# An early-fusion kernel on one core: a third of the scan's drive moved between engines, the performer merged across batches, and three smaller reorderings

### What is the reference?

```python
h = image_embedding(x)                                  # 4 x 512 rows
h = concatenate([h, mamba(x_txt)])                      # 4 x 128 rows, 2 blocks, 16 states
h = h + performer(layernorm(h))                         # 12 heads, 64 random features
h = h + attention(...);  h = h + top2_experts(...)
h = h + delta_attention(layernorm(h))
h = h + top1_experts(...)

# a Mamba block
xr, res = split(rmsnorm(x) @ in_proj_w)
xr = silu(conv4(xr) + conv_b)
dt, Bm, Cm = split(xr @ x_proj_w)
delta = softplus(dt @ dt_proj_w + dt_proj_b)
state = scan(exp(delta * A) * state + delta * Bm * xr)  # along time, for 16 states
y = sum_n(state_n * Cm_n) + xr * D
out = (y * silu(res)) @ out_proj_w

# performer: qp, kp = relu(q @ f) + eps, relu(k @ f) + eps
# out = qp @ (kp.T @ v) / (qp @ sum(kp))

# delta attention, chunks of the sequence
T = inverse(I + tril(k_beta @ k.T, -1))                 # one small system per chunk and head
S = S + k.T @ (T @ v - (T @ k_beta) @ S)                # in order of the chunks
# beside it: two depthwise FIR filters of v (3 and 7 taps), an identity path,
# softmax weights over the paths, gates
```

### What was edited?

In the text part du times B is made for two of the three blocks by DVE in PSUM; for the last block ACT copies the row of B to SBUF, POOL multiplies, and ACT copies the product into PSUM. PE adds a state's read product two states later instead of one. The softplus chain, the convolution's start and the closing addition work per block of 512 columns or per half. The performer's hardware loop is unrolled, and the norm, the turning and the projections of q and k of batch b+1 stand among the work of batch b. In the routing the counts of batch b come ahead of the logits of batch b+1. In the delta stage ACT copies the dot products out of PSUM, DVE masks them per run, and the first run's systems are solved as soon as its own 20 chunks are stored. The last batch's filters in the mixing stage come ahead of its shares and own paths.

```diff
@@ text_embedding: gpsimd, vector @@
+                def last_drive(l, n):
+                    at = l * STATES + n + 1
+                    pool.wait_ge(b_ready, at)
+                    if n >= 2:
+                        pool.wait_ge(part_placed, at - 2)
+                    nc.gpsimd.tensor_tensor(part_drive[:, n % 2, :], du[:, LAST, :], b_row[:, n % 2, :], ALU.mult).then_inc(part_made, 1)
+
                 for l in range(LAYERS):
+                    pool.wait_ge(du_ready, l + 1)
+                    last_drive(l, 0)
                     for n in range(STATES):
                         at = l * STATES + n + 1
+                        if n + 1 < STATES:
+                            last_drive(l, n + 1)
                         pool.wait_ge(scanned, at + 2)
                         pool.wait_ge(read_free, at)
                         pool.wait_ge(c_ready, at)
...
                     for f in range(FT):
+                        dve.wait_ge(xz_taken, l * 2 * FT + f + 1)
...
                     nc.vector.tensor_copy(xdbl[:, :], bank[0:XD, XDB, :]).then_inc(xd_ready, 1)
+                    for f in range(FT):
+                        dve.wait_ge(dt_psum, l * FT + f + 1)
+                        nc.vector.tensor_scalar(raw_delta[:, f, :], bank[:, DT + f, :], par[:, f, DT_B:DT_B + 1], None, ALU.add).then_inc(z_ready, 1)
...
+                    dve.wait_ge(z_ready, l * FT + FT)
+                    own.count(nc.vector.tensor_scalar(delta[:, :, :], raw_delta[:, :, :], 0.0, None, ALU.max))
+                        dve.wait_ge(e_ready, l * FT + f + 1)
+                        nc.vector.tensor_scalar(w[:, f, :], e[:, f, :], 1.0, None, ALU.add).then_inc(w_ready, 1)
+                    for f in range(FT):
+                        dve.wait_ge(w_ready, l * FT + f + 1)
+                        own.step(nc.vector.scalar_tensor_tensor(lost[:, f, :], w[:, f, :], -1.0, e[:, f, :], ALU.add, ALU.subtract))
+                        own.count(nc.vector.tensor_tensor(delta[:, f, :], delta[:, f, :], lost[:, f, :], ALU.subtract))
+                    own.wait()
                     dve.wait_ge(u_ready, l * FT + FT)
-                    own.step(nc.vector.tensor_tensor(du[:, :, :], delta[:, :, :], u[:, :, :], ALU.mult))
+                    for f in range(FT):
+                        dve.wait_ge(ln_ready, l * FT + f + 1)
+                        own.step(nc.vector.tensor_tensor(delta[:, f, :], delta[:, f, :], ln_w[:, f, :], ALU.add))
+                        nc.vector.tensor_scalar(capped_delta[:, f, :], delta[:, f, :], MAX_DELTA, None, ALU.min).then_inc(capped, 1)
+                        product = nc.vector.tensor_tensor(du[:, f, :], delta[:, f, :], u[:, f, :], ALU.mult)
+                        if f < LAST:
+                            own.count(product)
+                    own.wait()
+                    own.announce(product, du_ready, l + 1)

                     for n in range(STATES):
                         at = l * STATES + n + 1
                         dve.wait_ge(bc_psum, at)
-                        own.announce(nc.vector.tensor_tensor(drive, du[:, :, :], wide(bank[:, BN, :]), ALU.mult), driven, at)
+                        dve.wait_ge(b_ready, at)
+                        own.announce(nc.vector.tensor_tensor(drive[:, 0:LAST, :], du[:, 0:LAST, :], wide(bank[:, BN, :], LAST), ALU.mult), driven, at)
+                        dve.wait_ge(part_placed, at)
                         dve.wait_ge(decay_ready, at)
                         dve.wait_ge(read_ready, at)
                         own.announce(nc.vector.tensor_tensor_scan(state[:, n % 2, :, :].rearrange("p f n -> p (f n)"),
...
+                    for two in range(B // 2):
+                        dve.wait_ge(out_psum, l * (B // 2) + two + 1)
+                        for b in range(two * 2, two * 2 + 2):
+                            x = h[:, b * TB + TB - 1, :]
+                            nc.vector.tensor_tensor(x, x, bank[:, OUT + two, (b % 2) * C:(b % 2 + 1) * C], ALU.add).then_inc(x_ready, 1)
+                        dve.wait_ge(x_ready, l * B + two * 2 + 3)
+                        if l + 1 < LAYERS:
+                            for b in range(two * 2, two * 2 + 2):
+                                square(b)
@@ text_embedding: scalar @@
+                    for f in range(FT):
+                        act.wait_ge(z_ready, l * FT + f + 1)
+                        own.step(nc.scalar.activation(e[:, f, :], raw_delta[:, f, :], ACT.Abs))
+                        nc.scalar.activation(e[:, f, :], e[:, f, :], ACT.Exp, scale=-1.0).then_inc(e_ready, 1)
+                    for f in range(FT):
+                        act.wait_ge(w_ready, l * FT + f + 1)
+                        nc.scalar.activation(ln_w[:, f, :], w[:, f, :], ACT.Ln).then_inc(ln_ready, 1)
+                    act.wait_ge(capped, l * FT + FT)
+
...
+                    def copy_b(n):
+                        act.wait_ge(b_psum, l * STATES + n + 1)
+                        nc.scalar.activation(b_row[:, n % 2, :], bank[:, BN, :], ACT.Copy).then_inc(b_ready, 1)
+
+                    def copy_c(n):
                         act.wait_ge(bc_psum, l * STATES + n + 1)
                         act.wait_ge(read_ready, l * STATES + n + 1)
                         nc.scalar.activation(c_row[:, n % 2, :], bank[:, CN, :], ACT.Copy).then_inc(c_ready, 1)
+
+                    def place_last(n):
+                        act.wait_ge(part_made, l * STATES + n + 1)
+                        act.wait_ge(scanned, l * STATES + n + 2)
+                        nc.scalar.activation(drive[:, LAST, :], part_drive[:, n % 2, :], ACT.Copy).then_inc(part_placed, 1)
+
+                    copy_b(0)
+                    decays(0)
+                    for n in range(STATES):
+                        place_last(n)
+                        copy_c(n)
+                        if n + 1 < STATES:
+                            copy_b(n + 1)
+                            decays(n + 1)
@@ text_embedding: tensor @@
-                        ins = nc.tensor.matmul(bank[:, DT + f, :], dt_w[COPIED:, f * P:(f + 1) * P], xdbl[COPIED:, :], start=True, stop=True)
-                    ins.then_inc(dt_psum, 1)
+                        nc.tensor.matmul(bank[:, DT + f, :], dt_w[COPIED:, f * P:(f + 1) * P], xdbl[COPIED:, :], start=True, stop=True).then_inc(dt_psum, 1)
                     pe.wait_ge(stack_ready, l * 2 + 2)
-                    pe.wait_ge(ln_ready, l + 1)
...
                             pe.wait_ge(driven, at)
-                        nc.tensor.matmul(bank[:, BN, :], words.pick16[:, n, :], stack[:, :], start=True, stop=True)
+                            pe.wait_ge(b_ready, at)
+                        nc.tensor.matmul(bank[:, BN, :], words.pick16[:, n, :], stack[:, :], start=True, stop=True).then_inc(b_psum, 1)
                         if n > 0:
                             pe.wait_ge(c_ready, at)
                         nc.tensor.matmul(bank[:, CN, :], words.pick16[:, STATES + n, :], stack[:, :], start=True, stop=True).then_inc(bc_psum, 1)
-                    def add_read(n):
+                    def add_read(n, blocks):
                         pe.wait_ge(read_ready, l * STATES + n + 3)
-                        for f in range(FT):
+                        for f in blocks:
                             ins = nc.tensor.matmul(bank[:, Y + f, :], ident[:, :], read[:, n % 2, f, :], start=(n == 0), stop=(n == STATES - 1))
-                        ins.then_inc(read_free, 1)
+                        if LAST in blocks:
+                            ins.then_inc(read_free, 1)

                     b_and_c(0)
                     for n in range(STATES):
+                        if n > 1:
+                            add_read(n - 2, range(LAST))
                         if n + 1 < STATES:
                             b_and_c(n + 1)
-                        if n > 0:
-                            add_read(n - 1)
-                    add_read(STATES - 1)
+                        if n > 1:
+                            add_read(n - 2, (LAST,))
+                    for n in (STATES - 2, STATES - 1):
+                        add_read(n, range(FT))
...
+                        if b % 2 == 1:
+                            ins.then_inc(out_psum, 1)
@@ performer: vector @@
+                def normed(b, s):
+                    if s == 0:
+                        dve.wait_ge(z.rstd_ready, b + 1)
+                        if b >= 1:
+                            dve.wait_ge(z.psum_ready, b)
...
+                        if ahead:
+                            moment(b + 1, s)
+                    if ahead:
+                        variances(b + 1)
...
                                                               ALU.max, ALU.add))
+                        if ahead and j >= 1:
+                            normed(b + 1, j - 1)
...
-                    norm_rows(nc, dve, own, z, lambda s: h[:, following(b) * TB + s, :], b + 1)
...
+                    if ahead:
```

(122 more changed lines are left out.)

169 lines of the change are left out of this document (77 added, 92 removed).

### Where does the old version spend its time?

One profiled execution on the slowest core, in us unless ns is written; L12 is line 12 of the kernel. 1 busy time (PEld: TensorE's weight loads), 2 busy tenths in 40 slices (PEclk: granted clock), 3 DMA queues, 4 the chain that ended last, 5 costly groups with the idle time before them and its releaser, 6 DMA issues. The chain is left out here.

```text
span 2288.8 us, 49569 instructions
## 1 busy us (share of the span) xinstructions
PE 1787.3 (78%) x19310; PEld 1385.9 (61%) x19311; DVE 1308.7 (57%) x2913; ACT 880.2 (38%) x1817; POOL 400.8 (18%) x396
## 2 busy tenths in 40 slices
PE   8999956656688857999996299965884659965895
PEld 8999932312477744344445299963663659964794
DVE  6565559679455565878756322224876665547232
ACT  6565535254000024477773033324441224411342
POOL 0000005326100020000002422230000435513121
PEclk9999978879799978799996599987887555575897
DMA  5110000000000014012206211122110330006112
GB/s 169 38 35 11 9 13 0 0 0 0 1 1 0 0 34 130 21 36 53 43 11 259 71 49 52 52 76 66 18 30 5 69 70 0 0 15 252 44 48 92
DMA packets 115085, 107.34 MB, mean 47 GB/s; under 512 B 53091, under 2 KB 104352, under 8 KB 114338
## 3 DMA queue, kind: packets, MB, share of 16 engines
q1 hardware_dynamic: 107970, 92.18, 14.6%
q0 software_dynamic: 6720, 13.80, 1.8%
q10 hardware_dynamic: 288, 0.00, 0.0%
HBM read 78.78 MB, written 34.67 MB: 50 GB/s over the span
## 5 line engine op out<-in xcount | busy, mean ns | idle before, releaser
L374 PE MATMUL img_out<-img_w,img_feat 128*128 128x192 f32 x1728 | 283.3, 328 | 12.4 <-ACT img_feat L352 9.1
L374 PEld LDWEIGHTS img_out<-img_w,img_feat 128*128 128x128 f32 x1728 | 282.7, 191 | 12.3 <-ACT img_feat L352 8.8
L1271 DVE TENSOR_REDUCE att_peak<-att_bank 128x1 f32<-128x512 f32 x240 | 153.1, 684 | 39.5 <-PE att_bank L1378 38.0
L1325 ACT ACTIVATE att_probs<-att_bank 128x512 f32<-128x512 f32 x240 | 131.9, 609 | 70.6 <-PE att_bank L1390 70.4
L297 DVE SCALAR_TENSOR_TENSOR img_rest<-img_x,img_back,img_whole 128x1024 f32<-128x1024 f32 x60 | 77.0, 1283 | 118.3 <-ACT img_whole L339 118.3
L448 POOL TENSOR_TENSOR txt_read<-txt_state,txt_c_row 128x1536 f32<-128x1536 f32 x32 | 110.0, 3436 | 166.0 <-DVE txt_state L516 166.0
L1378 PE MATMUL att_bank<-values_k,values_q 96*128 96x512 bf16 x480 | 123.7, 323 | 8.2 <-DVEq L1264 6.4
L615 PE MATMUL txt_bank<-txt_read,all_ident 128*128 128x512 f32 x192 | 102.9, 677 | 33.5 <-POOL txt_read L448 33.5
L1390 PE MATMUL att_bank<-values_q,values_k 99*128 99x512 bf16 x480 | 113.8, 303 | 1.9 <-ACT att_probs L1325 1.0
L516 DVE TENSOR_TENSOR_SCAN txt_state<-txt_decay,txt_bank 128x1536 f32<-128x1536 f32 x32 | 107.3, 3353 | 1.1
L1938 PE MATMUL moe_slots_bank<-moe_w,moe_slots_hT 128*128 x576 | 101.8, 327 | 0.7 <-DVE moe_slots_y L1874 0.7
(11 more groups left out here) (463 smaller groups left out, 4081.9 us busy)
## 6 DMA issues: line engine op xcount, KB each, us to landing
moe_w<-in_moe_w SPq DMA_DIRECT2D x16, 576.0 KB
ffn_w<-in_ffn_w SPq DMA_DIRECT2D x16, 576.0 KB
qk_rows<-qk_parts SPq DMA_DIRECT2D x8, 720.0 KB, 5.8
values_q<-qk_rows SPq DMA_DIRECT2D x72, 80.0 KB, 2.7
values_k<-qk_rows SPq DMA_DIRECT2D x72, 80.0 KB, 3.1
img_x<-in_x SPq DMA_DIRECT2D x20, 256.0 KB, 2.9
moe_x_rows<-in_moe_blank SPq DMA_DIRECT2D x1, 4632.0 KB, 17.9
moe_slots_x<-moe_x_rows SPq DMA_DIRECT2D x48, 96.5 KB, 1.9
```

Source lines behind the costliest of these rows:

```text
L374: ins = nc.tensor.matmul(out[:, t, 0:C], feat[:, g % RING, part, t * P:(t + 1) * P], w[:, k, :], start=(k == 0), stop=(k == KTILES - 1))
L1271: ring.take(nc.vector.tensor_reduce(peak[:, j, s, 0:1], bank[:, slot, :], AX.X, ALU.max))
L1325: ring.take(nc.scalar.activation(probs[:, m % KEEP, j, 0:UNIT], bank[:, slot, :], ACT.Exp, scale=float(D) ** -0.5))
```

### What were the times without the change?

| | value |
|---|---|
| median of three runs | 2297.18 us |
| profiled execution, its own time | 2290.64 us |
| its span | 2288.8 us |
| mean granted clock | 0.835 |
| PE busy | 1787.3 us (78%) |
| DVE busy | 1308.7 us (57%) |
| ACT busy | 880.2 us (38%) |
| POOL busy | 400.8 us (18%) |

### Faster or slower?

The kernel now needs 2.8% less time.

The changed kernel takes 2227.92 us (median of four runs, 2225.47 to 2232.64) against 2297.11 us before: the ratio is 0.9715, with a 95% interval of 0.9696 to 0.9734, or 69 us less. The forecast was 2242 us. The profiled executions have spans of 2288.8 and 2223.7 us, 65.1 us apart.

What follows compares the result with a forecast made beforehand. DVE paces the state loop at 5.18 us a state, POOL becoming the bound after; PE bounds the performer. Terms 13 + 4 + 17 + 10 + 8 + 3 = 55 us off 2297 give 2242 us, 2218 to 2268 eight times in ten.

Steps and rivals of the forecast that it cites:

- State loop: Text part's state loop: drive split leaves POOL the bound at 4.7 to 4.8 us a state, 13 us less over 32 states.
- The way to the other side: Both state loops: TensorE stays low, PE needs 5.8 us a state, ACT copies delay dots: 2312 us; 0.02 slower by over 0.5%.
- Serial parts of the text: Between the state loops: little gain, as later convolution steps wait for ACT's gates and softplus work grows; 4 us, both layers.
- Performer: Performer stage, bound by PE: projections and norms moved into 14.1 us of waits and about as much again recover about 17 us.
- Delta stage: Delta solves, about 19 us each: first hides behind dot products, second waits for its systems, masks are added; about 10 us remain.
- Mixing: Mixing stage: last filters started ahead of the own paths hide mixing matmuls behind DVE work, about 8 us.
- Routing: Routing stage: 3 us less, given without a reason.

### Why was the prediction right, and where its terms were off?

The kernel went from 2297.11 to 2227.92 us, 69 us faster where 55 us were forecast; the sign and the size held. The total came out better than its terms: the delta stage gave a tenth of its 10 us, and 9.3 us came from a loop that nobody edited, which is luck. The main cause, shown: the merging of the performer's batches. With the performer alone put back the kernel took 2253.39 us, 25.5 us more than the 2227.92 us of the change; with its loop unrolled and the surplus fifth norm dropped, but each batch's norm and projections in their old places, it took 2251.45 us. The second cause is the scan's drive split between VectorE and GpSimd: 16.0 us in the state loops by the traces, 10.3 us in the time of the kernel with the drive put back whole. The third is the faster loop over the chunks.

**State loop, forecast 13 us, measured 16.0 us.** The forecast made GpSimd the new bound at 4.7 to 4.8 us a state, from a 3.44 us read and a 1.15 us block. That step isn't borne out: a state takes 4.65 us, which is VectorE's own 1.23 + 3.35 us and 0.07 us of gaps, the same gaps as before, and within a layer's loop its scans waited for nothing. GpSimd is as full, with a block of 1.27 us and the next read starting as it ends, so the traces don't show how much room it has left. With the drive whole again a state took 5.18 us, and the kernel 10.3 us more. The way to the other side, the tensor engine at its low level through both loops, did not arise: its granted clock over the two loops was 0.93 (349 to 418 and 486 to 556 us of the trace after), and its add-up matmuls took 98.0 us in 32 states, 3.06 us of each 4.65 us. The 4.58 us that this rival took for the low level were taken while the clock changed: the granted clock was 0.50 up to 504 us of that trace and 1.00 from 505 us on, in the middle of the row's matmuls.

**Serial parts of the text, forecast 4 us, measured 4.1 us.** From the start of layer 0's last scan to that of layer 1's first it is 1.9 us less (67.2 us instead of 69.0 us), from layer 1's last scan to the performer 3.4 us less (21.9 us instead of 25.3 us), and ahead of the first scan 1.2 us more. Only the middle one, which has the closing addition, is clear of the scatter: it took 25.3 us in three kernels with the old text part, while the stretch between the layers took 67.4 us in one of these three.

**Performer, forecast 17 us, measured 26.2 us: the term that was sized too small.** It was estimated from the 14.1 us that the tensor engine waited before the norm transposes and an equal sum of smaller waits, with only part of both recovered. Of the 14.1 us, 7.2 us stayed: that is one wait for the stage's first norm, ahead of which no earlier batch has work to give. The windows of the whole stage show the rest. Before:

```profile
core 0: us, PE busy (x) PEld busy (x) DVE busy (x) ACT busy (x) POOL busy (x), PEclk, DMA share, GB/s
597.00:814.00 217.00, 184.44 (x1034) 145.46 (x1034) 116.93 (x342) 15.03 (x42) 4.01 (x5) 0.97 0.00 0
```

After:

```profile
577.00:768.00 191.00, 179.25 (x1024) 144.36 (x1024) 109.71 (x326) 13.40 (x37) 4.30 (x5) 0.96 0.00 1
```

Unrolled, without the fifth norm, but unmerged:

```profile
582.00:794.00 212.00, 184.72 (x1024) 145.77 (x1024) 113.25 (x325) 13.40 (x37) 3.89 (x5) 0.97 0.00 1
```

The tensor engine was idle for 217.00 - 184.44 = 32.6 us and is now for 11.8 us: 20.8 us of idle time are gone, nearly two thirds, as the work put into the gaps also joined the two halves of the output matmuls. Unrolling and dropping the fifth batch's norm and its 10 transposes, which nobody read, took 5.3 us of idle time (32.6 to 27.3 us) and no busy time (184.44 and 184.72 us). The merging took the other 15.5 us of idle time, and 5.5 us of busy time as well, though both kernels record the same 1024 matmuls in the stage. A part of that can be seen: the 60 output matmuls of a batch take 6.84 us in one block and twice 3.59 us in two. Where the rest of the 5.5 us goes stays open. Neither the shorter busy time nor the fifth norm, which stood in the diff, was in the sum.

**Delta stage, forecast 10 us from hiding a solve, measured 0.8 us there: the step that failed.** The forecast took the first solve, 19 us, as hidden behind the dot products, and left 9 us for the second solve's wait for its systems and for the masks. VectorE in the timeline after:

```profile
1737.23 3.31 DVE L2657 TENSOR_TENSOR chunks_dot_rows<-chunks_dot_rows,l_upto 96x1280 f32<-96x1280 f32 x2 [14.83 <-ACT chunks_dot_rows L2724]
1751.59 0.36 DVE L2667 TENSOR_TENSOR delta_product<-delta_a,delta_inverse 120x120 f32<-120x120 f32 x1 [11.06 <-DMA delta_a<-g_rows]
...
1756.90 0.91 DVE L2667 TENSOR_TENSOR delta_product<-delta_a,delta_inverse 120x440 f32<-120x440 f32 x1
...
1766.76 0.62 DVE L2667 TENSOR_TENSOR delta_product<-delta_a,delta_inverse 120x440 f32<-120x440 f32 x1
...
1775.42 0.36 DVE L2667 TENSOR_TENSOR delta_product<-delta_a,delta_inverse 120x120 f32<-120x120 f32 x1 [1.62 <-DMA delta_a<-g_rows]
...
1794.61 2.89 DVE L2657 TENSOR_TENSOR chunks_dot_rows<-chunks_dot_rows,l_upto 96x1280 f32<-96x1280 f32 x2
```

and the DMA queue of SyncE there:

```profile
1737.18 0.67 SPq L2568 DMA_DIRECT2D g_rows<-chunks_dot_rows  x1
1742.74 2.90 SPq L2574 DMA_DIRECT2D delta_a<-g_rows  x6
1760.15 0.58 SPq L2568 DMA_DIRECT2D g_rows<-chunks_dot_rows  x1
1765.65 2.84 SPq L2574 DMA_DIRECT2D delta_a<-g_rows  x6
```

From the dots of a run to its solve it is 1737.2 to 1751.6 us for the first and 1760.2 to 1775.4 us for the second: some 15 us through memory, in two transfers each followed by a wait. Before, the second trip ran while the first run was being solved:

```profile
1816.12 0.58 SPq L2457 DMA_DIRECT2D g_rows<-chunks_k_dot  x1
...
1835.81 0.33 DVE L2540 TENSOR_TENSOR delta_product<-delta_a,delta_inverse 120x120 f32<-120x120 f32 x1
```

There the second solve starts at 1835.81 without a wait. Now the first solve begins only 8 us before the last dot and ends before the second run's systems are there. So from the last dot to the second solve it is 16.0 us, and the masks behind it take 2.9 us: 18.9 us where the forecast left 9 us, as much as the hidden solve had given. The first solve did not keep its pace beside GpSimd's expansions either: the product of 120x440 took 0.91 us at 1756.90, and 0.62 us at 1766.76 when GpSimd was quiet. This cost nothing at the end, as VectorE then still waited 1.62 us for the second systems. GpSimd was slowed as well between 1738 and 1760 us, 767 ns on average where its median over the stage is 608 ns:

```profile
L2597 POOL TENSOR_TENSOR delta_k_block<-l_kq,l_mask 96x256 f32<-96x256 f32 x20 | 15.2, 767 | 8.6 <-PE delta_bank L2788 8.6
```

The Trainium skill, SBUF — State Buffer, section "SBUF: two separate sides", says that VectorE and GpSimd share one pair of ports as an exclusive lock, which a VectorE operation with two SBUF inputs has to take while GpSimd reads SBUF. The trace agrees: both are longer together (0.91 us instead of 0.62 us, 767 ns instead of 608 ns). In the state loop, where the scan reads its drive from PSUM, it takes 3353 ns in each of 32 with GpSimd at work beside it, as in the kernel before.

**Dot products, not forecast, 3.4 us.** Before, the first copy out of PSUM stood behind VectorE's clearing of the inverses, and the tensor engine waited 7.9 us for it. ScalarE does the copy now and starts at once, though its pairs of chunks take longer, 2.24 us instead of 2.05 us. With the delta stage alone put back, the dots took 52.3 us.

**Chunk loop, not forecast, 9.3 us.** The loop's tensor program is the same in both kernels, and its step went from 3.99 to 3.77 us. It isn't the delta edits: with them undone the loop took 150.3 us. It goes with where the instructions of the tensor engine's hardware loop lie: the kernel before, with nothing but 12 idle semaphore increments ahead of that loop, went to 3.76 us a step and to 2285.28 us, ratio to the kernel before 0.9965 (0.9952 to 0.9979); with 33 of them it had 3.76 us a step and took 2286.95 us. By the timeline of the tensor engine the time is lost at the head of the pass, before:

```profile
1900.66 0.54 PE L2679 MATMUL delta_bank<-delta_solved_rk,delta_v_block 32*32 32x32 f32 x4
```

after:

```profile
1844.49 0.32 PE L2807 MATMUL delta_bank<-delta_solved_rk,delta_v_block 32*32 32x32 f32 x5
```

The first 4 matmuls of a pass spread over 0.54 us before, and 5 take 0.32 us after. In all eight kernels the tensor engine pauses some 0.33 us before the first matmul of a pass. In the kernel before alone there is a second pause: the first and second matmul of a pass start 0.26 us apart, as a rule, and 0.01 us in the other seven. The program has no wait between these two, so this pause is no wait for another engine; that speaks against the rival that the increments only shifted the loop in time. The Trainium skill, Runtime: NRT & Kernel Launch, section "Instruction fetch mechanics", says that a taken branch to a target outside the instructions held breaks the sequential fetch and stalls. The rows agree in that the loss stands one matmul behind the loop's branch; that it is the fetch, and which placements are bad, no run here shows.

**Mixing, forecast 8 us, measured 2.5 us.** The end of the last batch, after:

```profile
1696.80 5.49 PE L2458 MATMUL mix_bank<-mix_mixer,mix_fir 96*128 96x192 f32 x16 [14.32 <-DVE mix_fir L2303]
...
1699.15 1.16 DVE L2285 TENSOR_TENSOR mix_sum<-mix_kv,mix_weights 128x960 f32<-128x960 f32 x1
...
1702.72 1.02 DVE L2310 TENSOR_TENSOR mix_mixed<-mix_bank,mix_weights 128x384 f32<-128x384 f32 x2
...
1703.33 5.69 PEld L2458 LDWEIGHTS mix_bank<-mix_mixer,mix_fir 96*128 96x128 f32 x24 [1.56 <-DVE mix_mixed L2310]
```

The own paths now run beside the mixing matmuls, but these go through two PSUM banks that VectorE empties: after 16 of 40 the tensor engine waits for VectorE to come back from the own paths. From the last filter to the end, own paths included, it took 17.7 us before (11.6 us and 6.1 us of shares and own paths ahead) and 15.6 us after, so 2.1 us are gained at the end of the last batch. The forecast's step that failed here is the overlap: it took the mixing matmuls as hidden behind VectorE's work, and only 16 of 40 were. The stage as a whole varies by more than the gain between kernels with the same mixing program, 181.8 to 190.8 us in five, so no time shows it.

**Routing, forecast 3 us, measured 2.7 us** in the first routing, 111.0 to 108.3 us. Four of the five kernels with the new order took 108.2 to 108.5 us, but one took 113.8 us, and no run undid this edit, so the term fits and is not shown. The second routing can't be told from the scatter of what follows.

The terms that were forecast come to 16.0 + 4.1 + 26.2 + 0.8 + 2.5 + 2.7 = 52.3 us instead of 55 us, and the dots and the chunk loop add 12.7 us that were not in the sum: 65.0 us, as the two spans have it but for 0.1 us. That 52.3 us stand so near 55 us is in part luck too: the performer's 9 us too much make up for the delta stage's 9 us too little. The medians lie 4 us further apart, since the profiled execution before was 6.5 us under its median and that after 2.5 us under its own.

### What carries over to other kernels?

Where one engine bounds a stage but idles between kinds of work, count its idle time over the whole stage, not at the largest wait: work of the next batch that fills the gaps got nearly two thirds of it here. Leave out the wait for the very first input, which no merging fills. A loop that prepares one batch too many is work to be dropped. Before hiding a computation behind the one that feeds it, measure the trip of the data between them, and see whether the second half's trip was hidden by what you move. When a stage that nobody edited changes its pace, shift its hardware loop by a few idle instructions before looking for a cause in the edits.

### What did the runs show of the hardware that was not expected?

- A hardware loop of the tensor engine ran at 3.99 us a pass in one placement of its instructions and at 3.76 to 3.77 us in seven others, 6% of the loop. The slow one has a pause of 0.26 us between its first and second matmul, with no wait in the program there.
- Semaphore increments on the tensor engine are not free: 12 ahead of a loop put 1.6 us before its first result, 33 put 5.0 us.
- A store to memory and six loads back took about 15 us from the last value made to the first one used, twice in the same kernel (14.4 and 15.3 us).
- GpSimd's product of 512 columns from SBUF took 1.27 us and its read of 1,536 columns 3.44 us, back to back with a scan on VectorE that kept its 3353 ns.
